# A graph layer on one core: layernorm statistics joined on GpSimd, x behind the adjacency, unread matrix work in the front, the last tile in halves

**Trace summary.** The page is one execution under the profiler, slowest core; times in us unless marked ns, Lnnn a source line. Parts: engine busy times, 40 slices in busy tenths (PEclk is TensorE's granted clock), DMA queues, the critical chain, the costliest instruction groups (busy, mean ns, idle before and its releaser), DMA issues.

```text
span 408.8 us, 6108 instructions
## 1 busy us (share of the span) xinstructions
PE 376.0 (92%) x2097; PEld 199.5 (49%) x2097; DVE 318.8 (78%) x744; ACT 189.1 (46%) x411; POOL 81.0 (20%) x171
## 2 busy tenths in 40 slices
PE   4547677999999999999999999999999999999993
PEld 3547672444445454545444445444544544454442
DVE  2796997999968989889898459967975796679155
ACT  1564884679987778767744114312201221112010
POOL 0089432043422413132211040400000000000000
PEclk9986998999999999999999999999999999999999
DMA  8999998202251514233335028941140122012212
GB/s 267 353 378 377 386 302 232 54 0 61 71 170 63 161 45 129 103 100 107 130 129 178 3 78 271 353 124 51 34 123 2 51 79 77 0 53 78 78 51 77
DMA packets 69535, 54.99 MB, mean 135 GB/s; under 512 B 2816, under 2 KB 58240, under 8 KB 69504
## 3 DMA queue, kind: packets, MB, share of 16 engines
q1 hardware_dynamic: 69504, 54.60, 41.9%
HBM read 39.91 MB, written 14.68 MB: 134 GB/s over the span
## 4 chain that ended last, share of the span: by engine, by line
PE 74%; DVE 12%; ACT 4%; SPq 4%; DMA 3%; issue 2%; DVEq 0%; ACTq 0%
PE ps L1091 12%; PE ps L1093 12%; PE ps L1092 12%; PE ps L1079 10%; PE ps L1081 10%; PE ps L1080 10%; SPq L382 3%; DVE S L734 3%; DMA S<-in_adj_dram 3%; DVE S L753 3%; ACT S L607 2%; PE ps L1129 2%; PE ps L1127 2%; PE ps L1128 2%; ACT ps L588 2%
## 5 line engine op out<-in xcount | busy, mean ns | idle before, releaser
L1080 PE MATMUL ps<-S,hbuf 128*128 128x512 f16 x256 | 97.0, 379 | 0.0
L1079 PE MATMUL ps<-S,hbuf 128*128 128x512 f16 x240 | 91.0, 379 | 0.3 <-DVE S L753 0.3
L1081 PE MATMUL ps<-S,hbuf 128*128 128x512 f16 x240 | 91.0, 379 | 0.0
L1091 PE MATMUL ps<-S,hbuf 128*128 128x512 f16 x160 | 60.6, 379 | 0.0
L1092 PE MATMUL ps<-S,hbuf 128*128 128x512 f16 x160 | 60.6, 379 | 0.0
L1093 PE MATMUL ps<-S,hbuf 128*128 128x512 f16 x160 | 60.6, 379 | 0.0
L646 ACT ACTIVATE g<-ps 128x512 f16<-128x512 f32 x32 | 18.7, 596 | 74.4 <-DVE ps L833 32.0
L1029 PE MATMUL ps<-ident,S 128*128 128x128 f32 x160 | 25.8, 330 | 18.2 <-issue 10.9
L607 ACT ACTIVATE S<-S,dneg 128x512 f16<-128x512 f32 x54 | 37.8, 717 | 7.9 <-DVE S L753 5.8
L588 ACT ACTIVATE ps<-hbuf,lnt 128x128 f32<-128x128 f32 x96 | 38.5, 450 | 2.9 <-DVE hbuf L726 2.8
L753 DVE SCALAR_TENSOR_TENSOR S<-S,dneg 128x512 f16<-128x512 f32 x54 | 39.1, 738 | 0.4
(11 more groups left out here) (118 smaller groups left out, 645.1 us busy)
## 6 DMA issues: line engine op xcount, KB each, us to landing
S<-in_adj_dram SPq DMA_DIRECT2D x16, 1024.0 KB, 12.3
hbuf<-in_x_dram SPq DMA_DIRECT2D x64, 128.0 KB, 3.7
sums<-in_x_dram SPq DMA_DIRECT2D x32, 256.0 KB, 2.8
out_dram<-sums SPq DMA_DIRECT2D x32, 256.0 KB, 2.3
t_forms<-work SPq DMA_DIRECT2D x24, 256.0 KB, 2.4
S<-t_forms SPq DMA_DIRECT2D x5, 1024.0 KB, 9.6
S<-t_forms SPq DMA_DIRECT2D x1, 768.0 KB, 9.8
S<-t_forms SPq DMA_DIRECT2D x1, 256.0 KB, 8.9
```

Source lines behind the costliest of these rows:

```text
L1079: nc.tensor.matmul(acc, h_hi, l_hi(t), start=(mt == 0), stop=False)
L1080: nc.tensor.matmul(acc, h_hi, l_lo(t), start=False, stop=False)
L1081: last = nc.tensor.matmul(acc, h_lo, l_hi(t), start=False, stop=(mt == T - 1))
L1091: nc.tensor.matmul(acc, a_hi, b_hi, start=starts, stop=False)
```

**Starting point.**

| what | value |
|---|---|
| time, median of 3 runs | 409.17 us (408.69 to 410.47) |
| the profiled execution: its time, its span | 410.6 us, 408.8 us |
| busy: PE, DVE, ACT, POOL | 376.0, 318.8, 189.1, 81.0 us |
| 20 to 40 us: PE, DVE, ACT, POOL busy, granted PE clock | 12.46, 15.03, 10.54, 17.98 us, 0.74 |
| 60 to 70 us: PE, DVE, ACT busy, granted PE clock | 5.90, 7.20, 4.78 us, 0.83 |
| 80 to 90 us: PE busy | 10.00 of 10 us |
| bn_stats on DVE: count, busy | 128, 27.4 us |

**Reference program.**

```python
h = maximum(layernorm(x, axis=-1), 0)          # x: (8, 2048, 128)
A_norm = relu((A + A.T) * 0.5)                 # A: (2048, 2048)
D = sum(A_norm, axis=1)
d = where(D > 0, D ** -0.5, 0)
L = eye(N) - d[:, None] * A_norm * d[None, :]
out = x + relu(einsum('nm,bmo->bno', L, einsum('bnf,fo->bno', h, W)))
```

**Patch.** The order of the blocks is changed in its last steps, six units of x instead of eight are loaded among the adjacency, and the last block comes in two halves. VectorE no longer aggregates the statistics: GpSimd joins the even and odd halves that bn_stats leaves and takes the root itself, for later units too. GpSimd also makes the low halves of units 4 and 5. After each of the steps 2 to 8 TensorE runs ten multiplications whose results are not read. Six filler multiplications instead of seven stand before the maximum is turned, eight after it. The products wait for the high half of L first and for the low half later. The last tile of the output is computed, split, multiplied, scaled and stored in two halves.

```diff
-DVE_MIRRORS = (1, 3)
+DVE_MIRRORS = [(1, 3), (1, 3), (1, 3), (1, 3), (1, 3), (1, 3)]
-LN_STEPS = (1, 3, 4, 5)
+LN_STEP = 1
-IDLE_TURNS = 7
+FRONT_STEPS = range(2, 9)
+FRONT_TURNS = 10
+IDLE_TURNS = (6, 8)
+LAST_W_AT = ((0, 4), (1, 1))
+POOL_UNITS = (4, 6)
+EARLY = 6
...
-    steps = [(0, 0), (0, 1), (1, 1), (0, 2), (1, 2), (0, 3), (1, 3), (2, 3), (2, 2), (3, 3)]
+    steps = [(0, 0), (0, 1), (1, 1), (0, 2), (1, 2), (0, 3), (1, 3), (2, 2), (2, 3), (3, 3)]
...
-    x_step = [0, 0, 1, 1, 2, 2, 3, 4]
-    stat_slot = [-9, -9, -8, -8, -7, -7, -6, -5]
-    h_slot = [-7, -6, -5, -5, -4, -4, 0, 0]
-    h_slot += [13, 15, 18, 20, 23, 25, 28, 31]
+    x_step = [0, 0, 0, 0, 1, 1]
+    stat_slot = [-10, -10, -10, -10, -9, -9, -1, 0]
+    h_slot = H_EARLY + list(LATE_H)      # [-8, -7, -6, -6, -5, -5] and (5, 6)
+    h_slot += [16, 19, 22, 25, 28, 31, 34, 38]
...
+                whole = (i, j) != steps[-1]
+                for k0, done in [(0, adj_in[i][j])] if whole else [(0, adj_in[i][j]), (GRP // 2, adj_half)]:
...
 # GpSimd, for each two units
+                nc.gpsimd.tensor_tensor(t, mean_e, mean_o, ALU.subtract).then_inc(ln_halves, 1)
+                nc.gpsimd.tensor_tensor(neg_mean, mean_e, mean_o, ALU.add).then_inc(ln_halves, 1)
+                nc.gpsimd.tensor_tensor(v, m2_e, m2_o, ALU.add).then_inc(ln_halves, 1)
...
+                nc.gpsimd.tensor_tensor(y, v, mhalf[:], ALU.pow).then_inc(ln_chain, 1)
...
+            def split_h_lo(u):
+                pool.wait_ge(h_hi_ready, u + 1)
+                nc.gpsimd.tensor_tensor(hbuf[:, u, 1, :], xn_buf(u), hbuf[:, u, 0, :], ALU.subtract).then_inc(h_lo_pool, 1)
...
 # VectorE
-                for b in range(GRP):
-                    dve.wait_ge(stats_raw, GRP * u + b + 1)
-                    last = nc.vector.bn_aggr(mv[:, u % LN_SLOTS, b, :], stats[:, u % 2, b, :])
...
             nc.vector.tensor_tensor(t, dsafe[:], y, ALU.mult).then_inc(deg_chain, 1)
+            take_diag(0)
             dve.wait_ge(max_turned, 1)
...
-            take_diag(0)
             dve.wait_ge(deg_chain, 10)
...
-            sum_c21(QUARTERS - 1)
-            split_g_lo(TILES - 1)
+            sum_last(0)
             finish_product(TILES - 2)
-            finish_product(TILES - 1)
+            split_last_lo(0)
+            sum_last(1)
+            scale_last(0)
+            split_last_lo(1)
+            finish_last(0)
+            scale_last(1)
+            finish_last(1)
...
 # TensorE
+            def keep_warm(s):
+                if s == FRONT_STEPS[0]:
+                    pe.wait_ge(w_chain, 8)
+                pe.wait_ge(a_added, GRP * s + 1)
+                for i in range(FRONT_TURNS):
+                    nc.tensor.matmul(ps[:, 0, 0:2 * P], w16[:, 0, :], w16[:].rearrange("p c f -> p (c f)"), start=True, stop=True)
...
+                if s in FRONT_STEPS:
+                    keep_warm(s)
...
-            pe.wait_ge(a_added, GRP * len(steps))
+            pe.wait_ge(m_taken_dve, sum(len(ks) for ks in DVE_MIRRORS))
             pe.wait_ge(h_hi_ready, 1)
-            keep_busy(0)
+            keep_busy(7, IDLE_TURNS[0])
...
+                if s < 2:
+                    pe.wait_ge(l_hi_ready, t + 1)
...
+                    nc.tensor.matmul(acc, hbuf[:, u, 0, at:at + P], l_hi(t), start=(i == 0), stop=False)
+                    nc.tensor.matmul(acc, hbuf[:, u, 1, at:at + P], l_hi(t), start=False, stop=False)
+                if s < 2:
+                    pe.wait_ge(l_lo_ready, t + 1)
...
+                    last = nc.tensor.matmul(acc, hbuf[:, u, 0, at:at + P], l_lo(t), start=False, stop=(i == T - 1))
...
+            wait_part(QUARTERS - 1, 4)
+            for h in range(2):
+                for i in range(HALF):
+                    last_part(h, i)
+                    if (h, i) in LAST_W_AT:
+                        multiply_w(TILES - 3 + LAST_W_AT.index((h, i)))
+            multiply_last(0)
+            multiply_last(1)
```

More of the change, by code:

```diff
@@ L45 @@
 ACCS = 6
+LAST_W_AT = ((0, 4), (1, 1))
 SUMS = 3
+POOL_UNITS = (4, 6)
+EARLY = 6
+LATE_H = (5, 6)
+H_LAG = 1
+EARLY_LO = {4: [4, 5]}
+DSV_AT = (9, 12)
+H_EARLY = [-8, -7, -6, -6, -5, -5]
 FORM_SLOTS = 4
@@ L171, in xn_buf, with xn_bank @@
         def xn_buf(u, b0=0, b1=GRP):
-            return x_buf(u, b0, b1) if u < UNITS else ps[:, XN_BANK, b0 * P:b1 * P]
+            return x_buf(u, b0, b1) if u < EARLY else ps[:, xn_bank(u), b0 * P:b1 * P]
+        def xn_bank(u):
+            return T_BANK if u % 2 and h_slot[u] < form_slot[0] else XN_BANK
+        row_tiles = list(range(EARLY)) + list(range(UNITS, UNITS + EARLY)) + [m for m in range(T) if m % UNITS >= EARLY]
         def piece_of(t):
             if t < STEPS:
-                return t % T, t // T
+                return row_tiles[t % T], t // T
             if t >= T3_FROM:
@@ L247, in gnn_layer @@
         out_done = [sem(f"out_done{s}") for s in range(SUMS)]
+        out_half = [sem(f"out_half{h}") for h in range(2)]
         ident_zero = sem("ident_zero")
@@ L312, in wait_xn, with wait_h_lo @@
         def wait_xn(eng, u):
-            if u < UNITS:
+            if u < EARLY:
                 eng.wait_ge(xn_ready, u + 1)
             else:
-                eng.wait_ge(xn2_ready, u - UNITS + 1)
+                eng.wait_ge(xn2_ready, u - EARLY + 1)
+        def wait_h_lo(eng, count):
+            first, last = POOL_UNITS
+            if first < count <= last:
+                eng.wait_ge(h_lo_pool, count - first)
+            else:
+                eng.wait_ge(h_lo_ready, count if count <= first else count - (last - first))
         def acc_bank(e):
@@ L404, in _ @@
                     load_adj(j, i)
-                for u in range(UNITS):
+                for u in range(EARLY):
                     if x_step[u] == s:
                         load_x(u)
-            for u in range(UNITS, 2 * UNITS):
+            for u in range(EARLY, 2 * UNITS):
                 load_x(u)
@@ L463, in _ @@
             reload_form(2)
-            for e in range(PLAIN_TILES - PAIR, TILES):
+            for e in range(PLAIN_TILES - PAIR, TILES - 1):
                 result(e)
+            b, g = tile_of(TILES - 1)
+            last_sums = sums[:, (TILES - 1) % SUMS, :].rearrange("p (i f) -> p i f", i=GRP)
+            for h in range(2):
+                rows = slice(h * GRP // 2, (h + 1) * GRP // 2)
+                sp.wait_ge(sum_ready, TILES + h)
+                sp.dma_start(out_rows[b, g][:, rows],
+                             last_sums[:, rows]).then_inc(out_half[h], 16)
             for s in range(SUMS):
-                sp.wait_ge(out_done[s], 16 * ((TILES - 1 - s) // SUMS + 1))
+                sp.wait_ge(out_done[s], 16 * ((TILES - 2 - s) // SUMS + 1))
+            for h in range(2):
+                sp.wait_ge(out_half[h], 16)
         @block.gpsimd
@@ L475, in _, with normalise @@
                                     pattern=[[-1, P]], channel_multiplier=1).then_inc(ident_ready, 1)
-            def normalise(first, part=0):
+            def normalise(first):
                 k = first // LN_BATCH
@@ new lines, in normalise @@
+                at = LN_OPS * k
+                pool.wait_ge(stats_ready, first + LN_BATCH)
+                if first >= EARLY + LN_RING * LN_BATCH:
+                    pool.wait_ge(xn2_ready, first - (LN_RING - 1) * LN_BATCH - EARLY)
+                nc.gpsimd.tensor_tensor(t, mean_e, mean_o, ALU.subtract).then_inc(ln_halves, 1)
+                nc.gpsimd.tensor_tensor(neg_mean, mean_e, mean_o, ALU.add).then_inc(ln_halves, 1)
+                nc.gpsimd.tensor_tensor(v, m2_e, m2_o, ALU.add).then_inc(ln_halves, 1)
@@ new lines, in normalise @@
+                pool.wait_ge(ln_halves, 6 * k + 1)
+                nc.gpsimd.tensor_tensor(t, t, t, ALU.mult).then_inc(ln_halves, 1)
+                pool.wait_ge(ln_halves, 6 * k + 2)
+                nc.gpsimd.tensor_scalar(neg_mean, neg_mean, -0.5, 0.0, ALU.mult, ALU.add).then_inc(ln_halves, 1)
+                pool.wait_ge(ln_halves, 6 * k + 4)
+                nc.gpsimd.tensor_scalar(t, t, 0.25 * F, EPS * F, ALU.mult, ALU.add).then_inc(ln_halves, 1)
+                pool.wait_ge(ln_halves, 6 * k + 6)
@@ L509, in normalise @@
-                if not early:
+                pool.wait_ge(ln_chain, at + 5)
+                if first >= EARLY:
                     nc.gpsimd.tensor_tensor(neg_mean, neg_mean, y, ALU.mult).then_inc(rstd_ready, 1)
@@ L516, in normalise @@
                                                        y[:, c:c + 1], ALU.add, ALU.mult)
-                    last.then_inc(xn_ready, 1)
+                    last.then_inc(xn_raw if POOL_UNITS[0] <= u < POOL_UNITS[1] else xn_ready, 1)
+                    if not POOL_UNITS[0] <= u < POOL_UNITS[1]:
+                        continue
+                    pool.wait_ge(xn_raw, u - POOL_UNITS[0] + 1)
+                    nc.gpsimd.tensor_scalar(xn_buf(u), xn_buf(u), 0.0, None, ALU.max).then_inc(xn_ready, 1)
             def scale_rows(g):
@@ L534, in add_x @@
```

(134 more changed lines are left out.)

144 lines of the change are left out of this document (67 added, 77 removed).

**After the run.** Change in run time: -1.1%.

| | kernel before | changed kernel |
|---|---|---|
| time, median (range) | 408.93 us (408.59 to 410.47, 4 runs) | 404.89 us (404.41 to 405.36, 4 runs) |
| ratio, 95% interval | | 0.9893 (0.9868 to 0.9919) |
| the profiled execution: its time, its span | 410.6 us, 408.8 us | 404.41 us, 402.6 us |

The kernel became 4.0 us faster; 7.5 us had been forecast.

The account below looks back on a forecast made before the run. Bounds where the change acts: adjacency stream, then VectorE; the degree chain behind TensorE's filler; a serial tail. Gains of 4.6 (front), 1.2 + 0.9 - 0.4 (to the products) and 1.2 (tail), about 7.5 us, gave 401.7 us, range 399.0 to 406.0.

Parts of the forecast that it names:

- The degree sum at 58.5 us: End of the front: all row sums of the adjacency forecast at 58.5 us instead of 63.3, 4.6 us gained.
- About 4 us of VectorE work removed: VectorE-bound stretch of the front: aggregations, late statistics and two units' low halves removed or moved, about 4 us.
- The two units of x, 1.4 us on the last byte: Adjacency stream: two units of x behind it bring its last byte about 1.4 us forward, to near 52.5 us.
- The clock: Front: sixteen transposes of 3.65 us at 32.66 us should run faster if the unread work holds the clock.
- Fillers started earlier and products that begin with the high half of L, less the late statistics: Degree sum to first product: earlier, one fewer filler gives 1.2 us, high halves first 0.9, late statistics take 0.4.
- The tail, 1.2 us: Kernel's end: halving shortens five serial steps of about 0.7 us by a third of a microsecond each, less interleaving: 1.2.
- The rival, 414 us: Front: clock stays low, seventy fillers sit between transposes, degree sum 5 us later: 414 us; chance of slower 0.05.

**Why the prediction had the direction right and the gain too large.**

The forecast was 401.7 us within 399.0 to 406.0, a gain of 7.5: 4.6 from the front, which reads the adjacency up to the degree sum (the moment when all its row sums are there), 1.7 from the way from there to the first product, 1.2 from the tail. Measured were 404.89 against 408.93 us, a gain of 4.0. The main cause of the 4.0 us gained is three parts that each give about 2 us. Loading two units of x (0.5 MB) behind the adjacency: with these loads put back the kernel took 406.9 us and the degree sum came at 63.91 instead of 61.74 us. The quicker way from the degree sum to the first product: 3.22 instead of 5.74 us in the two traces, and 406.9 us with it put back. The last tile in halves, with the tile before it out of its way: 5.2 instead of 7.8 us from the last product to the end in the traces, and 406.7 us with the tile whole. The unread multiplications between the steps of the front take part of it back: without them the kernel took 403.8 us, 1.1 us less (1.6 less by the ratio to the kernel before, which was timed again beside each of these runs and took 410.1 or 409.7 us).

That the time lies inside the range is in part luck: in the two traces the front gave 3.1 us less than forecast, the two other parts together 2.2 us more.

**The degree sum at 58.5 us: wrong, and this is where the expected gain went.** The forecast freed VectorE, which was busy for 20.00 of 20 us from 40 to 60 us, and let the sum follow the last byte of the adjacency, put at 52.5 us, by 6 us; no row stood behind these 6 us. (58.5 against 63.3 us is also 4.8 us and not the 4.6 of the sum.) VectorE was freed (16.36 of 20 us), but the sum came at 61.74 us. 0.9 us of the miss is the unread work, which I had put within TensorE's slack: it filled 1.09 us of each 4.6 us step on an engine that had become the path, and without it the sum came at 60.87 us. The other 2.4 us is a chain that I had not walked through. Without the unread work, the last pair of blocks was taken up at 51.25 us; then came its transposes and additions, the last block's transposes into the accumulators that these additions free (to 56.4 us), its additions to 58.8, the copies to the mirror block to 60.0 and the statistics of a late unit, to the sum at 60.87. That is 9.6 us of work handed from engine to engine, whatever VectorE's load was earlier.

Part of this chain is new with the change. Before, two single blocks followed the last pair of blocks, so its copies to the mirror block were done before the last block was added, and the sum followed the last additions by 0.8 us. In the new order the pair comes just before the last block, its copies stand behind the last additions on VectorE and ScalarE, and the sum follows by 2.0 us. So the last additions gained 2.7 us and the sum 1.5. The old order was not tried in the changed kernel.

**About 4 us of VectorE work removed: right as load, wrong as gain.** Up to the degree sum VectorE was busy for 43.4 instead of 47.4 us. With the aggregation put back on VectorE, as extra work, the kernel took 405.24 us, 0.35 us more in time and 0.2 us less by the ratio to the kernel before, so no difference clear of noise. The other relief of VectorE, two low halves on GpSimd and earlier statistics, was not tried by itself.

**The two units of x, 1.4 us on the last byte: the gain is real, but it does not come by the last byte.** The last block's transposes did not wait for data in the changed kernel (they waited for VectorE, to 55.61 us). With the loads put back it was the fifth of the front's ten steps that started later, at 32.93 instead of 32.06 us, after a longer idle time and with its transposes on a slower clock; TensorE, without a gap from there on, carried the 2.2 us to the end of the front. The 1.4 us fit the blocks in the middle of the front, for which TensorE waited in four of the five traces with the loads behind the adjacency; the share of the slow clock in the 2.2 us stays open.

**The clock: the forecast let the transposes at 32 us run faster through the unread work, and held against it that the clock might stay low.** In the profiled execution they took 3.08 instead of 3.65 us for sixteen, but that the unread work did this is not shown: without it they took 3.49 us and their step was done at the same time, added alone to the kernel before it left them at 3.65 us, and in three other executions of kernels with it they took 1.94 us. The level from 40 to 60 us was the full one, 2.4 GHz (granted 1.00), before the change, after it, and without the unread work. Added to the kernel before, the work brought the seven fillers (the unread multiplications ahead of the turned maximum) from 3.17 to 1.68 us and moved the last additions from 59.95 to 61.18 us, and the time was 410.57 against 410.12 us. The Trainium skill, "TensorE: Matmul & The Clock Gate", section on the HAM clock gate, has an idle array at 1.2 GHz and a busy one at 2.4. The traces show both lengths: 0.45 us a filler in the kernel before, after 2.77 us of waiting, and 0.25 us in the changed kernel, after 2.05 us. But a wait does not settle it: after the same 2.05 us six fillers took 2.44 us, 0.41 each, in the run with the aggregation put back.

**Fillers started earlier and products that begin with the high half of L, less the late statistics, 1.2 + 0.9 - 0.4 = 1.7 us: right, mis-sized.** The stretch fell by 2.5 us: 1.3 from the sum to the reduction of the turned maximum, which had waited 1.47 us for TensorE behind its fillers and now follows VectorE's own operations without a wait, 0.2 in the short operations after it, 1.1 from the scale to the first product. The next weight load then waited 0.53 us for a low half, which put the products back by about 0.2 us (the first six took 1.52 us, the next six 1.29).

**The tail, 1.2 us: right, mis-sized.** It gave 2.6 us in the traces; by the run with the tile whole again 1.8 us in time, 1.3 by the ratio. The steps from the last product to the last addition fell from 5.0 to 2.9 us: halved operations (0.71 to 0.45, 0.61 to 0.39 us) and the tile before the last, whose two operations of 0.70 us had held up the last tile. The rest is the last store, of half the size: 2.3 us from the last addition's end to the end of the span, before 2.7.

**The rival, 414 us because the clock stays low and the unread work sits between the transposes:** half of it happened. The work was on the path, but mostly at the full clock, and moved the sum by 0.9 us instead of 5.

The parts put back sum to 4.7 us in time (2.0 + 2.0 + 1.8 - 1.1) and to 3.5 by the ratios (2.0 + 1.8 + 1.3 - 1.6), around the 4.0 measured; each ratio is known to about 0.25%, 1 us. The new order of the blocks, the last block in halves and the low halves on GpSimd were not put back. Why some executions of the kernel before take 410.5 and others 408.6 us is open; it is part of why the traces differ by 6.2 us and the medians by 4.0.

**What to carry to other kernels.**

When the busiest engine of a stretch is relieved, don't take its saved time as the gain: walk the last two steps of the stretch operation by operation, from the last data to the result, since that chain is a floor that no load shows. Fillers meant to hold the clock belong where the engine waits anyway, and must be done by the end of that wait (fourteen that took 4.88 us held the next operation up by 3.15 us); between steps that have become the path they are work like any other, and a run without them tells which it is. Ask also what a new order puts behind the last piece of work. Loads that a streaming front doesn't need go behind the stream, and the last tile of a kernel is worth splitting, with everything else moved out of its way.

**What the runs showed that I had not expected.**

The same step of the front ran on either clock in kernels with the same front. In the profiled execution of the changed kernel sixteen transposes at 32 us took 3.08 us; with the last tile whole (nothing in the front changed) they took 1.94 us, and with the aggregation back 1.94 as well:

```profile
32.09 1.94 PE L1133 MATMUL ps<-ident,S 128*128 128x128 f32 x16 [3.04 <-issue]
...
37.47 1.94 PE L1133 MATMUL ps<-ident,S 128*128 128x128 f32 x16 [0.60 <-issue]
...
42.86 1.94 PE L1133 MATMUL ps<-ident,S 128*128 128x128 f32 x16 [0.61 <-issue]
```

These rows are of the run with the aggregation back. The step began as in the changed kernel (32.09 against 32.06 us), and the next one began 0.87 us sooner (37.47 against 38.34). But the one after that began only 0.06 us sooner (42.86 against 42.92): TensorE had waited 0.60 and 0.61 us, by elimination for data, and the fillers ahead of the maximum began at 61.01 us, against 61.04. So a gain on the clock is only kept where the data is already there.

GpSimd's small operations did not keep their length. In the changed kernel the chain that joins the statistics of two units, 128x8 elements an operation, ran from 14.61 to 18.9 us for the first units and from 65.14 to 73.3 us at the start of the products, with single operations at 0.70 and 1.59 us instead of 0.20. What lengthened them is not shown. The chain of waits does not pass through GpSimd, so this stayed off the path.
